# Maxima that read PSUM, distances on ScalarE, graph masks on VectorE and one bias product in an eight-layer graph kernel

## The diff under test

Maxima: VectorE reads the broadcast rows straight from PSUM, in four instructions of 512 columns a unit instead of two of 1024. The copies to SBUF by ScalarE go. Three banks hold broadcasts, and other products of the stage share one bank instead of two.

Final choices: ScalarE writes the distance of each of 50 places from each chosen position (16 instructions of 50 columns, `measure`), and one VectorE instruction compares with zero and multiplies by the row (`find_rows`), in place of two. It runs two rounds after its choice. The last four choices move to rounds 19 to 22, the copy of the rows from round 28 to 25. The four writes of a quarter of `mix` become one.

Graph masks: VectorE makes them instead of GpSimd. Experts: one product of 512 columns puts the bias down first, in place of four products of 128 columns.

```diff
-            @block.gpsimd
-            def _(pool):
-                pool.sem_inc(s_bias, 1)
-                with pairs(pool) as i:
-                    for k in range(2):
-                        n = i * 2 + k
-                        pool.wait_ge(s_adj[k], START + i * 16 + 16)
-                        pool.nop(nofuse=True)
-
-                        pool.wait_ge(s_turn if over_rows else s_em, START + n * TILES)
-                        pool.nop(nofuse=True)
-                        pool.tensor_scalar(bias[k][:, :, :], adj_t[k][:, :, :], 0, mask_value, ALU.is_le,
-                                           ALU.mult).then_inc(s_bias, 1)
...
+                def make_bias(n, k):
+
+                    dve.wait_ge(s_adj[k], START + (n - k) * 8 + 16)
+                    dve.nop(nofuse=True)
+                    dve.wait_ge(s_turn if over_rows else s_em, START + n * TILES)
+                    dve.nop(nofuse=True)
+                    dve.tensor_scalar(bias[k][:, :, :], adj_t[k][:, :, :], 0, mask_value, ALU.is_le,
+                                      ALU.mult).then_inc(s_bias, 1)
...
                         norm(*front)
+                        make_bias(*front)
                         copy_h(*front)
...
+        w2, b2 = sb("w2", [P, E, F, D]), sb("b2", [1, E, TILES, D])
...
+                    pe.matmul(down[j % 2][:, :], core.ones_row[:, :], b2[:, j % E, :, :].rearrange("o t d -> o (t d)"),
+                              start=True, stop=False)
                     for t in range(TILES):
                         o = down[j % 2][:, t * P:(t + 1) * P]
                         for f in range(F):
-                            pe.matmul(o, hidden[j % 2][f][:, t * P:(t + 1) * P], w2[:, j % E, f, :],
-                                      start=(f == 0), stop=False)
-                        last = pe.matmul(o, core.ones_row[:, :], b2[:, j % E, :], start=False, stop=True)
+                            last = pe.matmul(o, hidden[j % 2][f][:, t * P:(t + 1) * P], w2[:, j % E, f, :],
+                                             start=False, stop=(t == TILES - 1 and f == F - 1))
                     last.then_inc(s_down, 1)
...
+                            pe.matmul(third[c % 2][:, :], core.ones_row[:, :],
+                                      b3[:, c, :, :].rearrange("o t d -> o (t d)"), start=True, stop=False)
                             for t in range(TILES):
                                 o = third[c % 2][:, t * P:(t + 1) * P]
-                                pe.matmul(o, h2[c % 2][:, t * P:(t + 1) * P], w[:, 2, c, :], start=True, stop=False)
-                                last = pe.matmul(o, core.ones_row[:, :], b3[:, c, :], start=False, stop=True)
+                                last = pe.matmul(o, h2[c % 2][:, t * P:(t + 1) * P], w[:, 2, c, :],
+                                                 start=False, stop=(t == TILES - 1))
                             last.then_inc(s_3, 1)
...
-    FINAL_AT = {7: 0, 10: 1, 13: 2, 16: 3, 20: 4, 21: 5, 23: 6, 24: 7}
-    final_at = sorted(FINAL_AT)
-    WEIGH_AT, WEIGHED_AT, TURN_AT, ROWS_AT = 25, 26, 27, 28
+    FINAL_AT = {7: 0, 10: 1, 13: 2, 16: 3, 19: 4, 20: 5, 21: 6, 22: 7}
+    APART_AT = {at + 1: h for at, h in FINAL_AT.items()}
+    FIND_AT = {at + 2: h for at, h in FINAL_AT.items()}
+    find_at = sorted(FIND_AT)
+    WEIGH_AT, WEIGHED_AT, TURN_AT, ROWS_AT, FIRST_MIX_AT = 23, 24, 25, 25, 28
...
-    AHEAD = 2
+    AHEAD = 3
...
+            apart = sb("apart", [P, K, CAND])
...
+        cast, misc = core.bank[5:8], q_bank
...
-                    dve.tensor_copy(pos_f[:, :], pos[:, :]).then_inc(s_final, 1)
-                    dve.wait_ge(s_final, START + base + 6)
-                    dve.wait_ge(s_rank, START + (T * H + sum(at <= final_at[h] for at in RANK_AT)) * RANK)
-                    dve.tensor_tensor(same[:, :, :], places[:, :].unsqueeze(1).to_broadcast([P, K, CAND]),
-                                      pos_f[:, :].unsqueeze(2).to_broadcast([P, K, CAND]), ALU.is_equal).then_inc(s_final, 1)
-                    dve.wait_ge(s_final, START + base + 7)
-                    dve.tensor_tensor(same[:, :, :], same[:, :, :],
-                                      cand_row[:, h % HH, :].unsqueeze(1).to_broadcast([P, K, CAND]),
-                                      ALU.mult).then_inc(s_final, 1)
-                    dve.wait_ge(s_final, START + base + 8)
-                    dve.tensor_reduce(row_f[:, h, :], same[:, :, :], AX_X, ALU.add).then_inc(s_final, 1)
+                    dve.wait_ge(s_apart, START + T * H + h)
+                    dve.tensor_scalar(minus_pos[:, :], pos[:, :], -1.0, None, ALU.mult).then_inc(s_final, 1)
+
+                def find_rows(T, h):
+
+                    base = (T * H + h) * FOUND
+                    if h == 0 and T:
+                        dve.wait_ge(s_qw, START + uses["turn", T - 1] + 1)
+                    dve.wait_ge(s_apart, START + T * H + h + 1)
+                    dve.wait_ge(s_rank, START + (T * H + sum(at <= find_at[h] for at in RANK_AT)) * RANK)
+                    dve.wait_ge(s_found, START + base)
+                    dve.scalar_tensor_tensor(out=same[:, :, :], in0=apart[:, :, :], scalar=0.0,
+                                             in1=cand_row[:, h % HH, :].unsqueeze(1).to_broadcast([P, K, CAND]),
+                                             op0=ALU.is_equal, op1=ALU.mult).then_inc(s_found, 1)
+                    dve.wait_ge(s_found, START + base + 1)
+                    dve.tensor_reduce(row_f[:, h, :], same[:, :, :], AX_X, ALU.add).then_inc(s_found, 1)
...
-                    shape = [P, QROUNDS // TURNS, GROUP, H]
-                    now = weightT[:, q * QTOKENS:(q + 1) * QTOKENS].rearrange("p (a b j) -> p b a j", b=TURNS, j=GROUP)
-                    for b in range(TURNS):
-                        dve.tensor_tensor(mix[Q % 2][:, b:QROUNDS:TURNS, :, b * H:(b + 1) * H],
-                                          now[:, b, :, :].unsqueeze(3).to_broadcast(shape),
-                                          head_mask[:, :].unsqueeze(1).unsqueeze(1).to_broadcast(shape), ALU.mult
-                                          ).then_inc(s_mix, 1)
+                    shape = [P, TURNS, GROUP, H]
+                    now = weightT[:, q * QTOKENS:(q + 1) * QTOKENS].rearrange("p (b j) -> p b j", b=TURNS)
+                    dve.tensor_tensor(steps_of[Q % 2], now.unsqueeze(3).to_broadcast(shape),
+                                      head_mask[:, :].unsqueeze(1).unsqueeze(1).to_broadcast(shape), ALU.mult
+                                      ).then_inc(s_mix, 1)
...
-                    dve.wait_ge(s_spread, START + 2 + n * 2 + 2)
-                    for cc in range(TOGETHER):
-                        c = w % PASSES * TOGETHER + cc
-                        if d == 0:
-                            dve.tensor_scalar(acc[w % 2][:, cc, :], spread[n % AHEAD][:, :], wt[:, c, d:d + 1], None,
-                                              ALU.add).then_inc(s_max, 1)
-                        else:
-                            dve.wait_ge(s_max, START + (n - 1 + AHEAD) * TOGETHER + cc + 1)
-                            dve.scalar_tensor_tensor(out=acc[w % 2][:, cc, :], in0=spread[n % AHEAD][:, :],
-                                                     scalar=wt[:, c, d:d + 1], in1=acc[w % 2][:, cc, :],
-                                                     op0=ALU.add, op1=ALU.max).then_inc(s_max, 1)
-                    if d == D - 1:
+                    for g in range(2):
+                        dve.wait_ge(s_cast, START + n * 2 + g + 1)
+                        row = cast[(n * 2 + g) % AHEAD][:, :]
                         for cc in range(TOGETHER):
                             c = w % PASSES * TOGETHER + cc
-                            dve.wait_ge(s_max, START + (n + AHEAD) * TOGETHER + cc + 1)
+                            best_so_far = acc[w % 2][:, cc, g * NODES:(g + 1) * NODES]
+                            if d == 0:
+                                dve.tensor_scalar(best_so_far, row, wt[:, c, d:d + 1], None, ALU.add).then_inc(s_max, 1)
+                            else:
+                                dve.wait_ge(s_max, START + ((n - 1) * 2 + g) * TOGETHER + cc + 1)
+                                dve.scalar_tensor_tensor(out=best_so_far, in0=row, scalar=wt[:, c, d:d + 1],
+                                                         in1=best_so_far, op0=ALU.add, op1=ALU.max).then_inc(s_max, 1)
...
+                def measure(T, h):
+
+                    n = T * H + h
+                    act.wait_ge(s_final, START + (n + 1) * FINAL)
+                    if n:
+                        act.wait_ge(s_found, START + (n - 1) * FOUND + 1)
+                    for r in range(K):
+                        last = act.activation(apart[:, r, :], places[:, :], ACT.Identity, bias=minus_pos[:, r:r + 1],
+                                              scale=1.0)
+                    last.then_inc(s_apart, 1)
...
```

(80 more changed lines are left out.)

94 lines of the change are left out of this document (46 added, 48 removed).

## What the kernel has to compute

```python
# tropical layer, for each of 512 output features c (in 4 chunks of 128); xn = normed x
z = max over d of (xn[:, d] + wt[c, d]) + bt[c]           # 128 max-plus steps
cvx = max over p of (z * sl_cvx[c, p] + of_cvx[c, p])     # 8 pieces
ccv = min over p of (z * sl_ccv[c, p] + of_ccv[c, p])
# mixed, gated with a linear branch, projected back to 128 features

# memory layer, for each token and each of 8 heads; xn = normed x
scores, idx = top_k(sim, 16)                               # two halves, 128 keys each
score = scores[0][:, None] + scores[1][None, :]            # 50 of the sums can be in the top 16
index = idx[0][:, None] + 128 * idx[1][None, :]
final_scores, pk_idx = top_k(score, 16)                    # the "final choice"
final_indices = take_along_axis(index, pk_idx)             # 128 table rows a token
w = softmax(final_scores)
k, v = sums of w * (rows of a table)                       # then causal attention
# graph attention layers mask the scores where adj <= 0; experts are dense layers with a bias
```

## Where the time went without the edit

| What | Value |
|---|---|
| Time, median of 3 runs | 25287.17 us (25268.79 to 25292.87) |
| Profiled execution, its own time and its span | 25290.66 us, 25288.9 us |
| Busy in the span: TensorE, VectorE, ScalarE, GpSimd | 66%, 72%, 45%, 53% |
| Granted clock of TensorE, mean | 0.732 |
| First and last gather of the memory layer start | 11634.6 us, 25197.5 us |
| Gathers of the memory layer, number and mean | 8192, 1060 ns |
| The same from 23200 to 24800 us, memory layer alone | 970 ns |
| Mask of a graph on GpSimd, number and mean | 48, 7146 ns |
| Bias products of the routed experts, 14200 to 16000 us, instructions and mean | 192, 368 ns |
| 2048-column reduction on VectorE in the graph layer, mean | 2279 ns |

### Its profile

The page is one execution under the profiler, slowest core; times in us unless marked ns, Lnnn a source line. Parts: engine busy times, 40 slices in busy tenths (PEclk is TensorE's granted clock), DMA queues, the critical chain, the costliest instruction groups (busy, mean ns, idle before and its releaser), DMA issues. The chain is left out here.

```text
span 25288.9 us, 337474 instructions
## 1 busy us (share of the span) xinstructions
PE 16573.3 (66%) x91305; PEld 11695.9 (46%) x91432; DVE 18250.6 (72%) x38638; ACT 11256.9 (45%) x19940; POOL 13400.0 (53%) x12518
## 2 busy tenths in 40 slices
PE   8979999999999834454555554555545555544444
PEld 5749999999999521132222231222232222332222
DVE  5548888888888359947888748888748888644442
ACT  2328888888888324532333322333422333411111
POOL 2216666666666110004777706777607777427776
PEclk9979999999999965565666665666665666655555
DMA  0012222222222000002333302333203333213333
GB/s 24 13 27 48 48 48 48 47 48 48 48 48 48 13 21 2 0 16 63 94 94 94 90 21 76 94 94 94 76 19 94 94 93 93 62 40 103 103 104 96
DMA packets 673495, 1507.89 MB, mean 60 GB/s; under 512 B 224402, under 2 KB 301207, under 8 KB 671388
## 3 DMA queue, kind: packets, MB, share of 16 engines
q0 software_dynamic: 524288, 1116.47, 18.3%
q1 hardware_dynamic: 148252, 380.32, 4.5%
HBM read 1482.72 MB, written 6.95 MB: 59 GB/s over the span
## 5 line engine op out<-in xcount | busy, mean ns | idle before, releaser
L2234 POOL DMA_INDIRECT fm_ring<-in_table,fm_rowsT x8192 | 8682.4, 1060 | 3094.5 <-issue 2476.8
L2435 DVE SCALAR_TENSOR_TENSOR fm_acc<-fm_spread,fm_wt,fm_acc 128x1024 f32<-128x1024 f32 x4064 | 5000.3, 1281 | 1221.5 <-ACT fm_spread L2603 1138.8
L1567 POOL DMA_INDIRECT f_from_src<-source_table,f_src_row x4096 | 4054.2, 990 | 2451.1 <-DVE f_src_row L1611 1226.4
L1820 PE MATMUL bank<-f_spread,f_is_low 128*128 128x320 f32 x32768 | 4937.4, 310 | 1.9
L1820 PEld LDWEIGHTS bank<-f_spread,f_is_low 128*128 128x128 f32 x32768 | 4811.8, 188 | 7.9 <-issue 7.7
L2772 PE MATMUL bank<-fm_ring,fm_mix 128*32 128x256 f32 x16384 | 1981.4, 571 | 3654.7 <-DMA fm_ring<-in_table,fm_rowsT 3599.9
L1756 ACT ACTIVATE f_is_low<-f_apart,f_one 128x512 fp32r<-128x512 f16 x4096 | 2966.7, 724 | 981.9 <-PE bank L1820 452.6
L2603 ACT ACTIVATE fm_spread<-bank 128x512 f32<-128x512 f32 x4096 | 2218.0, 595 | 2348.7 <-PE bank L2819 1454.2
L1701 DVE TENSOR_TENSOR f_spread<-f_parts,bank 128x1280 fp32r<-128x1280 f32 x2048 | 2923.0, 1476 | 13.7 <-PE bank L1820 13.7
L1750 ACT ACTIVATE f_apart<-f_numbers,f_minus_low 128x512 f16<-128x512 f16 x4096 | 2894.4, 707 | 13.8 <-DVE f_minus_low L1667 13.8
L2819 PE MATMUL bank<-fm_stacked,fm_choose 96*128 96x512 bf16 x4096 | 1965.2, 561 | 1181.3 <-ACT fm_spread L2603 1166.5
(11 more groups left out here) (390 smaller groups left out, 26478.0 us busy)
## 6 DMA issues: line engine op xcount, KB each, us to landing
f_low_row<-dst_bits SPq DMA_DIRECT2D x256, 512.0 KB
f_high_row<-dst_bits SPq DMA_DIRECT2D x256, 512.0 KB
fm_ring<-in_table,fm_rowsT POOLq DMA_INDIRECT x8192
g_adj<-in_adj SPq DMA_DIRECT2D x64, 1024.0 KB, 5.4
f_from_src<-source_table,f_src_row POOLq DMA_INDIRECT x4096
fm_stacked<-fm_parts SPq DMA_DIRECT2D x96, 64.0 KB, 2.0
f_w<-in_experts_w SPq DMA_DIRECT2D x4, 1152.0 KB
out<-x_resident SPq DMA_DIRECT2D x1, 4096.0 KB, 15.9
```

Source lines behind the costliest of these rows:

```text
L1567: pool.indirect_dma_start(out=from_src[k][:, c, :], out_offset=None, in_=scratch[0][:, :], in_offset=bass.IndirectOffsetOnAxis(ap=src_row[ ...
L1820: last = pe.matmul(region(b), is_low[r][:, b * P:(b + 1) * P], spread[c // TOGETHER % 2][:, q, c % TOGETHER, :, :].rearrange("p h f -> p ( ...
L2234: pool.indirect_dma_start(out=ring[k % RING][:, j, :], out_offset=None, in_=io["table"][:, :], in_offset=bass.IndirectOffsetOnAxis(ap=rows ...
L2435: dve.scalar_tensor_tensor(out=acc[w % 2][:, cc, :], in0=spread[n % AHEAD][:, :], scalar=wt[:, c, d:d + 1], in1=acc[w % 2][:, cc, :], op0= ...
```

## Expected

VectorE was taken to bound the tropical layer alone, GpSimd's gathers the joint stages. Terms of -530, +120, +25, -45, -80 and -150 us sum to about -660 us, giving 24620 us, range 24200 to 25000.

## Measured

Faster: a run takes 3.1% less time than it did.

The changed kernel takes 24505.38 us (median of 4 runs, 24484.98 to 24523.83); the kernel before takes 25281.65 us beside it. The ratio is 0.9693, with a 95% interval of 0.9676 to 0.971: 776 us faster. The profiled execution has a span of 24510.0 us.

What follows compares the result with a forecast made beforehand.

Steps and rivals of the forecast that it cites:

- Gathers beside maxima: Joint stages: with PSUM as one input of all maxima, the mean gather falls from 1073 ns to about 0.98 us.
- The forecast's example of 1.52 us: A gather starting inside a maxima instruction with two SBUF inputs takes 1.52 us; undisturbed it takes 0.95 us.
- Price of four instructions for two: Tropical layer: a unit grows by 0.33 us, 28 units a tile by 9 us; first tropical stage +120 us.
- Length of a joint tile: Joint stages: gathers need 164 us a tile, VectorE about 161; expected 169 us, 11 less, -530 us in 48 tiles.
- Final choices: Joint tile: one 800-column pass less in each of eight choices returns 8 us, one write instead of four 2 us.
- Earlier rows, ends of the stages and the last stage: Ends of the joint stages +25 us; earlier first rows and the last stage -45 us.
- Bias products: Experts: one 512-column product for four of 128, at 368 ns an instruction, saves about 1 us a turn: -150 us.
- Graph masks: Graph stages: GpSimd's 7.1 us mask goes, VectorE pays about 2.3 us for it: -80 us over 48 graphs.

## Review

### Why the prediction was right, and where its sizes were off

The kernel was forecast at 24620 us, faster by 660 us, and measured at 24505.38 us, faster by 776 us, inside the range. Half of the gain, 389 us, lies in the three joint stages, in which GpSimd's gathers of the memory layer run beside the tropical maxima. Its main cause is that VectorE's maxima no longer have two SBUF inputs. The mean gather fell from 1090 to 976 ns. With the maxima cut to the same 512 columns but still read from SBUF, it stayed at 1082 ns and those stages at 3173 to 3179 us. With maxima from PSUM, and the final choices and their rounds as before, it was 989 ns and the stages took 3022 to 3027 us. About 329 us come from the experts, with their bias products, and 175 us from the graph layers, with their masks; the first tropical stage lost 122 us.

- **Gathers beside maxima.** Forecast: 0.98 us on average instead of 1.07 (1.09 over the joint stages), because a gather that starts in an instruction with two SBUF inputs is held. Measured: 0.976 us. In the joint stages a gather that started during the maxima took 1201 ns on average before and 955 ns after; with VectorE idle at its start it took 946 and 945 ns. The forecast's example of 1.52 us was a long one: half of the gathers that started in maxima stayed under 1 us. The Trainium skill's "SBUF — State Buffer", section "Who interferes with whom", says that a VectorE instruction with two SBUF inputs contends with a GpSimd instruction that reads SBUF, and that one with at most one SBUF input, outside the fast two-port modes, does not. A gather reads its row numbers (`fm_rowsT`) from SBUF. By that rule, this case's traces agree: 28% of the gathers took over 1000 ns with both inputs in SBUF, 9% with one in PSUM.
- **Price of four instructions for two.** Forecast: a unit of the tropical layer (one `d` for two chunks and two graphs) grows from 2.48 to 2.8 us, 0.33 us more, and the first tropical stage by 120 us. Measured: 2.73 us in the timeline, 0.25 us more, and 122 us (1562.4 to 1684.1 us). That the stage met the forecast so closely is luck. 512 units at 0.33 us are 169 us, from which about 50 us of waits were taken off; at 0.25 us they are 128 us, and VectorE's waits before the maxima fell only from 43.2 to 28.5 us in 1400. With narrow maxima on copies in SBUF the stage took 1687.9 us, so the price is the width's, and reading PSUM added nothing. In a joint tile there are 30.5 units, not 28 as forecast, and the maxima grew from 75.0 to 82.5 us, against 9 us forecast.
- **Length of a joint tile**, the 32 rounds with 128 gathers. Forecast: 169 us instead of 180, and 530 us less in 48 tiles. This term was sized too large. Measured: 171.2 us on average between the copies of the rows, instead of 179.2 us, and 389 us less over the three stages, their starts and ends included. VectorE paces a tile now: with half of the maxima's columns left out a tile took 163.0 us and GpSimd all but stopped waiting for TensorE (10.7 us in 1600). What the forecast sized too small are VectorE's waits. It was given about 161 us with small gaps; it executes for 150.4 us of a tile and idles for 21 us. Of that, 82 us in 1800, or 8 us a tile, are waits for ScalarE's distances, and 58 us in 1800 are waits for the broadcasts in the three banks. The moved rounds bring about most of the first kind. The last four choices stand in four consecutive rounds, and each waits until ScalarE has written the distances of the one before. With the old rounds and all else changed, that wait fell from 70.7 to 20.8 us in 1800, a tile to 166.9 us and the kernel to 24297.26 us.
- **Final choices.** Forecast: one pass less of 1 us in each of eight choices returns 8 us a tile, one write of the weights for the sums (`mix`) instead of four another 2 us. The pass did go, 997 ns of it, and the writes fell from 5.9 to 2.3 us a tile. But with both passes back on VectorE a tile took 171.8 us with the moved rounds and 170.5 us with the old ones. So ScalarE's part returned 0.6 us in the kernel as changed and 3.6 us with the old rounds; the rest turned into waits.
- **Earlier rows, ends of the stages and the last stage.** Forecast: 45 us less and 25 us more. Measured: the first gather comes 148 us after the start of a joint stage instead of 153 us, in the last stage 97 us instead of 94 us. The time after the last gather of a joint stage stayed at 142 us (141 us before), and the last stage is 7 us shorter. A tile's gathers did not wait for rows except at the start of a stage, so earlier rows had nothing to shorten elsewhere.
- **Bias products.** Forecast: 150 us, about 1 us for each turn of the experts. This term was less than half of what was measured: the routed experts gained 226 us in 96 turns and layers 1 and 2 gained 103 us, of it 79 us in 64 turns of layer 2's experts and 18 us in 16 turns of layer 1's MLP. In float32 each product stands in the trace as two instructions, so four products were eight instructions of 368 ns, 2.3 us of TensorE a turn with eight weight loads beside them, and now are two of 640 ns, 1.1 us a turn. Where the granted clock was 0.95 before and after, in layer 2's experts, a turn gained 1.2 us, close to the forecast. A turn of the routed experts gained 2.4 us. There the granted clock, a mean of stretches at 1.2 and at 2.4 GHz, also rose from 0.69 to 0.78, and products that were not changed became shorter, those of 512 columns from a mean of 800 to 601 ns. This is what the forecast had no term for. With the four products back the routed stages took 218 to 223 us at 0.72, against 170 to 171 us, and layers 1 and 2 took 8805.5 us, against 8706.4 us and 8809.6 us before.
- **Graph masks.** Forecast: 80 us. Measured: 175 us. VectorE's price for a mask was taken as 2.3 us from a reduction of as many columns and is 1.22 us, which makes 52 us over 48 graphs. The relief was also larger than a negation and a normalisation: the mask's addition went from 954 to 689 ns in layer 5 as well. With a useless operation of the same size back on GpSimd, layer 3 took 589.5 us against 520.0 us, and layers 3, 5 and 7 together lost 138 of the 175 us again. What the rest comes from is not shown.

The errors stand on both sides, about 150 us too much for the joint stages and the last one (550 us forecast, 396 us measured) and 270 us too little for experts and graphs. The total came out within 115 us for that reason too, which is luck.

### What to carry to other kernels

Look at which of VectorE's inputs lie in SBUF when GpSimd issues indirect DMAs beside it: reading one of them straight from PSUM cost VectorE nothing an instruction (742 against 746 ns) and took 0.09 us off the mean of 6144 gathers (1082 to 989 ns, with instructions of the same width and the final choices alike). When a pass moves to another engine, leave rounds between the hand-over and the next use. The same distances on ScalarE saved 3.6 us a tile with spread rounds and 0.6 us with four in a row. Where a product with a row of ones adds a bias, count instructions, not rows: one wide product replaces four narrow ones and their loads. When several changes are made at once, put each back alone: the moved rounds, part of a change that gained 776 us, cost 208 us.

### What the runs showed of the hardware that was not expected

- A hold on the gathers is not proportional to the length of the instruction that holds. Four instructions of 0.75 us on SBUF data gave a mean gather of 1082 ns, two of 1.28 us gave 1090 ns; the share of held gathers rose from 28% to 51%.
- The hold works in both directions. Beside a GpSimd operation of 7.3 us VectorE's negation of four numbers took a mean of 1348 ns instead of 170 ns. In the kernel before, the 12 negations that ran beside a mask took 4731 ns each on average, and the other 36 took 170 ns.
- A float32 product over one row of weights costs as much as one over 128: 368 against 362 ns an instruction in the experts before. The Trainium skill's "TensorE: Matmul & The Clock Gate", section "Why this matters for your kernels", says of a single product over 32 rows that it takes the time of one over 128. The trace agrees, down to one row.
- The mask, 2048 columns of int32 to bf16, took VectorE 1222 ns alone, about 1.7 columns a ns, while the reduction of 2048 float32 columns took 2279 ns.
- The granted clock of the routed experts rose, from 0.69 to 0.78, when TensorE had less to do there, 121 us busy in 153 instead of 175 in 205. It was 0.72 with the products back. In layer 2's experts it was 0.95 both times. What decides it was not tried.
